# Attention heads of a four-layer block: projections emptied by one ScalarE copy and rotated from SBUF, one row of maxima, a third bank for maxima, another order of the pieces

## The chip, the cores and the metric

The kernel runs on one core of one Trainium2 chip. The metric is the device time of one execution in microseconds, lower is better. Times are medians of whole executions; the profile comes from one further execution. The core has TensorE (PE: matmuls; PEld is its loading of weights), VectorE (DVE), ScalarE (ACT), GpSimd (POOL) and SyncE (SP: issues DMAs), each with its own queue that is worked off in order. They meet through semaphores.

## The reference, cut to what matters

The program adds four layers to an input of two batches of 1024 tokens. The change lies in the first, the attention. Per batch there are 16 heads of 96 query and key features (32 without position, 64 rotated by position) and value width 32. Each head attends three times: to keys made from a latent (`a1`, causal), to 64 selected tokens (`a2`), and to keys projected from the tokens themselves (`a3`, causal). The three results are mixed with gates:

```
def _rope(x, cos, sin):
    x1, x2 = jnp.split(x, 2, axis=-1)
    return jnp.concatenate([x1 * c - x2 * s, x1 * s + x2 * c], axis=-1)
...
q = jnp.concatenate([q_nope, q_rope], axis=-1)
k1 = jnp.concatenate([k_nope, jnp.broadcast_to(k_rope, ...)], axis=-1)
ks = jnp.concatenate([ks[..., :NOPE], _rope(ks[..., NOPE:], cos, sin)], axis=-1)
kw = jnp.concatenate([kw[..., :NOPE], _rope(kw[..., NOPE:], cos, sin)], axis=-1)
a1 = _attn(q, k1, v1, causal=True)
a2 = _attn(q, ks, vs, causal=False)
a3 = _attn(q, kw, vw, causal=True)
out = g[:, 0] * a1 + g[:, 1] * a2 + g[:, 2] * a3
```

Softmax is made stable with a maximum per query; any value near the maximum will do, since it cancels.

## The kernel before

`attention_heads` runs once per batch. A head is a period of 13 **units** (`UNITS`), u = 0 to 12; the loop takes two heads per turn. A unit holds the scores of one block of 128 keys for 512 queries: units 0 to 3 are the first half of the queries, 4 to 11 the second (`HALF0` = 4), 12 the selected tokens (`SEL`). Each unit has two chunks of scores (`win` and `lat` keys, or the two halves for `SEL`), each of three float16 matmuls (high by high, high by low, low by high parts) into one of three banks `ps_s`; ScalarE takes the exponential into `prob` (L938). Three units later (`PV_LAG` = 3) `times_values` multiplies with the values and with ones in `ps_a` (L1203), for the selected tokens in `ps_b` (L1196).

Between these, TensorE prepares the **next** head. What shares the one bank `ps_q` is listed in `USES`, by unit: the six pieces of the next head (two halves each of the queries `q`, the token keys `win`, the latent keys `lat`), the rows of maxima (`max`), and the transposes that close a head (`pair` for the two halves, `sel`). Each use waits until the use before has been read out of `ps_q`. For a piece the readers are: ScalarE, which copies the 32 unrotated rows into `raw` (L957); VectorE, which does the rotation with three operations straight from `ps_q` (L1032, L1034, L1036); GpSimd, which adds both parts (L895), casts to float16 (L898) and subtracts for the low part (L900), and then signals `made`. `raw` and `rot` have two buffers, so piece j waits for `made` of piece j-2.

The maxima of the next head need its pieces (`NEEDS`). There are 26 per head: TensorE computes a block of scores into one of two banks `ps_m` (L1177, L1171) and VectorE reduces it (L1053, L1058 with the causal mask, L1063). `MAX_AT` gives which ones are issued in which unit: 3, 2, 2, 2, 4, 4, 4 and 5 in units 5, 6, 7, 8, 10, 11, 12 and 0. They are transposed into rows (L1120) and written beside the query features as two float16 rows, high by ScalarE (L960), low by VectorE (L1042), so that the matmul of scores subtracts them. `finish` (L991 to L1003) divides and adds a head's results into `o_tok`.

In each unit TensorE issues: first chunk of scores, a maximum, second chunk, a maximum, the use of `ps_q`, a third maximum, the product with the values, further maxima. VectorE takes: two maxima, its part of the use, the rest of the maxima. ScalarE takes: copies of `ps_a` or `ps_b` due in this unit (`COPY_A`, `COPY_B`), the unit's exponentials, its part of the use.

## Time and profile before

| | before |
|---|---|
| median of 3 runs | 4897.45 us (4892.45 to 4909.82) |
| the profiled execution | 4903.55 us, span 4901.8 us |
| TensorE busy | 4311.6 us (88%) |
| VectorE busy | 3130.3 us (64%) |
| ScalarE busy | 1903.9 us (39%) |
| GpSimd busy | 638.4 us (13%) |
| heads of the first batch | 518.8 to 1288 us of the span |
| heads of the second batch | 1399.5 to 2153 us |

How to read it: a row of the timeline has start, duration, engine, line, operation, output and inputs, and in brackets the idle time of that engine before it and what ended it. Matmul ends are modelled and overlap, so a matmul's cost is seen from start to start. The granted clock is the TensorE clock as a share of full speed. The rest of the program (layers before and after the heads) is not touched by the change.

### The profile page before, as it was taken

What the parts mean: (1) busy time and instruction counts of PE and PEld (TensorE: products, weight loads), DVE (VectorE), ACT (ScalarE), POOL (GpSimd) and SP (SyncE); (2) the same over time, 40 slices, a digit from 0 to 9 for tenths busy, and PEclk for the clock granted to TensorE, in tenths of its full rate; (3) what the DMA queues carried; (4) which work ended last, traced back from release to release, by engine and by line L of the source; (5) the groups of instructions that cost most, each with busy time, mean ns of one, the idle gap of its engine ahead of it and who ended that gap; (6) DMA issues with size and microseconds to landing.
All of it is one profiled execution on the core that took longest, in us unless ns stands there. A gap on an engine that the chain in (4) does not pass through costs nothing. (4 is left out here: it accounts for less than half of the span.)

```text
span 4901.8 us, 189947 instructions
## 1 busy us (share of the span) xinstructions
PE 4311.6 (88%) x75384; PEld 2987.7 (61%) x75384; DVE 3130.3 (64%) x17296; ACT 1903.9 (39%) x6735; POOL 638.4 (13%) x715
## 2 busy tenths in 40 slices
PE   8965889898879898876999999999999999997668
PEld 5622333333323333335889889888989888987346
DVE  5645555555245555544888788878878878886341
ACT  4411333333323334342444444444444444443121
POOL 0000333333033333323000000000000000000002
PEclk9986899999989999995555555555555555555769
DMA  2100000000000000010000000000000000000024
GB/s 70 35 28 7 4 4 4 3 4 2 21 3 5 2 3 2 2 46 2 4 4 4 5 4 4 4 5 4 4 5 4 4 5 4 4 4 3 14 93 114
DMA packets 52909, 66.91 MB, mean 14 GB/s; under 512 B 22185, under 2 KB 44721, under 8 KB 52110
## 3 DMA queue, kind: packets, MB, share of 16 engines
q1 hardware_dynamic: 47706, 51.51, 3.3%
q8 instruction: 558, 9.14, 0.8%
q0 software_dynamic: 3072, 4.26, 0.5%
q14 instruction: 241, 1.97, 0.1%
q10 hardware_dynamic: 1332, 0.02, 0.0%
HBM read 49.42 MB, written 6.36 MB: 11 GB/s over the span
## 5 line engine op out<-in xcount | busy, mean ns | idle before, releaser
L938 ACT ACTIVATE prob<-ps_s 128x512 f32<-128x512 f32 (+4 forms) x832 | 408.0, 499 | 635.7 <-PE ps_s L1154 617.8
L1616 PEld LDWEIGHTS ps_lstm<-hp,wh 128*128 128x128 f16 x12276 | 414.7, 106 | 265.1 <-DVE hp L1855 237.7
L1616 PE MATMUL ps_lstm<-hp,wh 128*128 128x2 f16 x12276 | 491.5, 167 | 92.2 <-DVE hp L1855 29.8
L1616 PE MATMUL ps_sru<-hp,wr 128*128 128x2 f16 x12276 | 469.6, 165 | 32.6 <-DVE hp L1876 32.6
L1710 ACT ACTIVATE gates<-pre 128x12 f32<-128x12 f32 x1024 | 219.2, 214 | 717.7 <-DVE pre L1754 717.7
L1622 PE MATMUL ps_sru<-hp,wr 128*128 128x4 f16 x12276 | 470.0, 166 | 3.9 <-DVE hp L1827 3.9
L1622 PE MATMUL ps_lstm<-hp,wh 128*128 128x4 f16 x12276 | 469.9, 166 | 0.0
L1616 PEld LDWEIGHTS ps_sru<-hp,wr 128*128 128x128 f16 x12276 | 406.5, 104 | 36.4 <-DVE hp L1876 36.4
L1622 PEld LDWEIGHTS ps_sru<-hp,wr 128*128 128x128 f16 x12276 | 406.5, 104 | 4.4 <-DVE hp L1827 4.4
L1622 PEld LDWEIGHTS ps_lstm<-hp,wh 128*128 128x128 f16 x12276 | 406.5, 104 | 0.0
L895 POOL TENSOR_TENSOR raw<-raw,rot 64x512 f32<-64x512 f32 x128 | 161.4, 1261 | 1466.2 <-DVE rot L1036 1455.5
L1203 PE MATMUL ps_a<-prob,v_head 128*32 128x512 f32 (+3 forms) x1536 | 322.0, 499 | 0.1
L1203 PE MATMUL ps_a<-prob,ones 128*32 128x512 f32 (+3 forms) x1536 | 322.1, 499 | 0.0
L1734 POOL COPY h2T<-ring 128x64 f32 (+1 forms) x64 | 15.2, 238 | 2300.2 <-DVEq L1839 2095.6
L1715 ACT ACTIVATE th<-cells 128x4 f32<-128x4 f32 x1024 | 210.5, 206 | 258.2 <-DVE cells L1848 258.2
L1722 ACT ACTIVATE th<-gates 128x4 f32<-128x4 f32 x1024 | 211.8, 207 | 254.8 <-DVE gates L1861 254.8
L1058 DVE CUSTOM_DVE_ANT_0 masked<-ps_m,strip 128x128 f32<-128x128 f32 (+3 forms) x512 | 245.6, 488 | 78.8 <-PE ps_m L1177 70.8
L1754 DVE TENSOR_REDUCE pre<-ps_lstm 128x12 f32<-128x24 f32 x1024 | 186.9, 182 | 130.8 <-PE ps_lstm L1622 56.9
L1622 PE MATMUL ps_lstm_o<-hp,wh 128*128 128x4 f16 x4092 | 251.7, 166 | 0.0
L1616 PE MATMUL ps_lstm_o<-hp,wh 128*128 128x2 f16 x4092 | 250.6, 165 | 0.0
L1719 ACT ACTIVATE gates<-pre 128x12 f32<-128x12 f32 x1024 | 223.0, 218 | 42.0 <-DVE pre L1754 42.0
L1063 DVE TENSOR_REDUCE row_max<-ps_m 128x1 f32<-128x512 f32 x256 | 176.6, 690 | 84.3 <-PE ps_m L1177 84.3
(450 smaller groups left out, 10469.0 us busy)
## 6 DMA issues: line engine op xcount, KB each, us to landing
ex_w<-in_fc_dram SPq DMA_DIRECT2D x16, 1024.0 KB
moe_w<-in_ew_dram SPq DMA_DIRECT2D x8, 1024.0 KB, 6.0
wk<-in_w_wink_dram SPq DMA_DIRECT2D x32, 96.0 KB, 2.0
rows_scratch<-rows SPq DMA_DIRECT2D x1, 2112.0 KB, 7.8
xT<-in_xT_dram SPq DMA_DIRECT2D x2, 1024.0 KB, 9.1
moe_w<-in_sw_dram SPq DMA_DIRECT2D x2, 1024.0 KB, 9.4
x_res<-in_xT_dram SPq DMA_DIRECT2D x2, 1024.0 KB, 6.4
out_dram<-base_rows SPq DMA_DIRECT2D x1, 2048.0 KB, 7.5
```

What stands on the lines that cost most here:

```text
L895: pool.tensor_tensor(src[0:ROPE, :], src[0:ROPE, :], rot[j % 2][:], ALU.add).then_inc(pool_step, 1)
L938: act.activation(prob[SLOT_OF[c]][0:rows, 0:n], ps_s[BANK_OF[c]][0:rows, 0:n], ACT.Exp, scale=SCALE / QK_SCALE ** 2).then_inc(exp_done, 1)
L1058: v.tensor_tensor_reduce(masked[j % 2][:, 0:n], bank[:, 0:n], k.strip[:, BANK - n:BANK], 1.0, LOWEST, ALU.add, ALU.max, top[par][:, qi, ki ...
L1063: v.tensor_reduce(top[par][:, qi, kind, span:span + 1], bank[:, 0:n], AX_X, ALU.max).then_inc(max_read, 1)
L1203: mm = pe.matmul(ps_a[(2 * j + kind) * VH:(2 * j + kind + 1) * VH, cols], values, probs[kind][:, 0:n], start=(kb == 0), stop=last)
L1616: pe.matmul(ps[:, s, 1, place[c], :], w2[:, q, c * P:(c + 1) * P], hp[:, q, 0, :], start=False, stop=False, skip_group_check=True)
L1622: mm = pe.matmul(ps[:, s, :, place[c], :], w1[:, q, c * P:(c + 1) * P], hp[:, q, :, :], start=False, stop=True, skip_group_check=True)
L1710: act.activation(g1[:, :, :, 1].rearrange("p g n -> p (g n)"), pre1[:], ACT.Sigmoid, scale=1.0 / PRE_SCALE).then_inc(gates1_ready, 1)
L1715: act.activation(th1[:], cells1[1 - s % 2][:, 1:].rearrange("p (n u) -> p n u", u=2)[:, :, 0], ACT.Tanh, scale=2.0).then_inc(th1_ready, 1)
L1719: act.activation(gates2, pre2[:].rearrange("p (g n) -> p g n", g=3), ACT.Sigmoid, scale=1.0 / PRE_SCALE).then_inc(gates2_ready, 1)
L1722: act.activation(th2[:], cell2[:, :, 2], ACT.Tanh, scale=2.0).then_inc(th2_ready, 1)
L1754: return v.tensor_reduce(out[:], ps[:, s].rearrange("p a c b -> p (c b) a"), AX_X, ALU.add)
```

## The change

1. **Pieces.** ScalarE copies all 96 rows of a `q` or `win` piece from `ps_q` to `raw`; this frees the bank. VectorE (`rotate`) makes the two products with the sine (`rot`) and one with the cosine (`straight`, new) from `raw` in SBUF; GpSimd adds `straight` and `rot` into `raw` and goes on as before.
2. **One row of maxima.** Only the float16 row written by ScalarE is kept; VectorE's second row goes, and the matmul of high keys by low queries has 96 rows instead of 99.
3. **Banks.** `ps_b` goes; the selected tokens' products use `ps_a` too, which is copied three times per head into `closed`. `ps_m` has three banks.
4. **Order.** Pieces in units 0, 2, 3, 4, 5, 6; rows of maxima in units 1 and 10; transposes in 7, 8 and 9. Maxima: one in unit 3, three each in units 5 to 12, one in unit 0. In a unit VectorE takes two maxima, a `finish`, the third maximum, the rotation.
5. **Waits.** A use of `ps_q` waits for one reader, ScalarE (`act_read`) or `finish` (`turned`). The period after the last head runs to unit 8 instead of 5.

```
-    USES = {0: ("q", 0), 1: ("win", 0), 2: ("max", 1), 3: ("lat", 0), 4: ("pair", 1), 5: ("sel", 0), 6: ("q", 1),
-            7: ("win", 1), 8: ("pair", 0), 9: ("lat", 1), 11: ("max", 0)}
+    USES = {0: ("q", 0), 1: ("max", 1), 2: ("win", 0), 3: ("lat", 0), 4: ("q", 1), 5: ("win", 1), 6: ("lat", 1),
+            7: ("pair", 1), 8: ("sel", 0), 9: ("pair", 0), 10: ("max", 0)}
+    AT = {use: u for u, use in USES.items()}
...
-    COPY_A = {2: (-1, 1), HALF0 + PV_LAG: (0, 0)}
-    COPY_B = 3
+    NA = len(BY_ACT)
+    MBANKS = 3
+    COPY_AT = {2: (-1, 1), 3: (-1, 2), 7: (0, 0)}
+    PV_OF = (HALF0, SEL, UNITS)
+    CLOSING = (("pair", 0), ("pair", 1), ("sel", 0))
...
-    MAX_AT = {5: (0, 3, 1), 6: (3, 5, 1), 7: (5, 7, 1), 8: (7, 9, 1), 10: (9, 13, 1), 11: (13, 17, 1), 12: (17, 21, 1),
-              0: (21, 26, 0)}
+    MAX_AT = {3: (0, 1), 5: (1, 4), 6: (4, 7), 7: (7, 10), 8: (10, 13), 9: (13, 16), 10: (16, 19), 11: (19, 22),
+              12: (22, 25), 0: (25, 26)}
...
-            for u in range(6):
+            for u in range(AT["sel", 0] + 1):
...
-                        pool.tensor_tensor(src[0:ROPE, :], src[0:ROPE, :], rot[j % 2][:], ALU.add).then_inc(pool_step, 1)
+                        wait_alone(pool, roped, head * NR + ROPES.index(use) + 1, passed)
+                        pool.tensor_tensor(src[0:ROPE, :], straight[j % 2][:], rot[j % 2][:], ALU.add).then_inc(pool_step, 1)
...
-                        act.mul(raw[j % 2][ROPE:QK, :], ps_q[ROPE:QK, :], QK_SCALE).then_inc(act_read, 1)
+                        rows = slice(ROPE if kind == "lat" else 0, QK)
+                        act.mul(raw[j % 2][rows, :], ps_q[rows, :], QK_SCALE).then_inc(act_read, 1)
...
-                            v.scalar_tensor_tensor(out=raw[j % 2][0:ROPE, :], in0=ps_q[0:ROPE, :], scalar=QK_SCALE, in1=cos,
-                                                   op0=ALU.mult, op1=ALU.mult)
...
-                            v.scalar_tensor_tensor(out=qT[par][1][MROW, cols], in0=ps_q[MROW, :], scalar=-1.0 / MAX_UNIT,
-                                                   in1=qT[par][0][MROW, cols], op0=ALU.mult, op1=ALU.subtract
-                                                   ).then_inc(dve_read, 1)
...
+                    for j in maxes[2:]:
+                        reduce_max(i, hd, u, j)
+                    if use in ROPES and there(i, hd, 1):
+                        rotate(i, hd, u, use)
+
+                def rotate(i, hd, u, use):
+
+                    head, j = head_of(i, hd, 1), PIECES.index(use)
+                    cols = slice(use[1] * BANK, (use[1] + 1) * BANK)
+                    a, z = slice(0, HR), slice(HR, ROPE)
+                    x, turn = raw[j % 2], rot[j % 2]
+                    cos, sin = k.cos[:, cols], k.sin[:, cols]
+                    wait_alone(v, act_read, head * NA + act_uses_before(u) + 1, passed)
+                    v.tensor_tensor(turn[a], x[z, :], sin[z], ALU.mult)
+                    v.tensor_tensor(turn[z], x[a, :], sin[a], ALU.mult)
+                    v.tensor_tensor(straight[j % 2][:], x[0:ROPE, :], cos, ALU.mult).then_inc(roped, 1)
...
-                        rows = QK if x else QKM
+                        rows = QK if x + y else QKM
...
-                    if not (isinstance(i, int) and head * NM + j < 2):
-                        wait_alone(pe, max_read, head * NM + j - 1, passed)
-                    bank = ps_m[j % 2]
+                    if not (isinstance(i, int) and head == 0 and j < MBANKS):
+                        wait_alone(pe, max_read, head * NM + j - (1 if j < NM % MBANKS else MBANKS - 1), passed)
+                    bank = ps_m[j % MBANKS]
...
-                    if u in (0, HALF0) and not (isinstance(i, int) and 2 * head + half == 0):
-                        wait_alone(pe, a_copied, 2 * head + half, passed)
-                    if u == SEL and not (isinstance(i, int) and head == 0):
-                        wait_alone(pe, b_copied, head, passed)
+                    which = {0: 0, HALF0: 1, SEL: 2}.get(u)
+                    if which is not None and not (isinstance(i, int) and head == 0 and which == 0):
+                        wait_alone(pe, a_copied, NF * head + which, passed)
...
-                    if len(maxes) > 2:
-                        row_maxima(i, hd, u, maxes[2])
...
-                    for j in maxes[3:]:
+                    for j in maxes[2:]:
                         row_maxima(i, hd, u, j)
```

## Rows read from the trace of the kernel before

**Rows 1.** Stretches: length; PE, PEld, DVE, ACT, POOL busy us; granted clock; DMA.
```profile
565.20:1255.27 690.07, 617.65 (x3838) 238.25 (x3837) 381.89 (x967) 266.11 (x518) 229.79 (x252) 0.97 0.01 3
1445.78:2119.09 673.31, 602.21 (x3837) 233.71 (x3836) 381.98 (x967) 266.17 (x518) 229.84 (x252) 0.99 0.01 3
1642.29:1880.03 237.74, 212.21 (x1371) 82.49 (x1371) 136.31 (x346) 95.04 (x185) 82.09 (x90) 1.00 0.01 3
```

**Rows 2.** TensorE's waits from 1642.29 to 1880.03: total us, times, longest us.
```profile
PE ps_m L1177 <- DVE row_max L1058: 9.9, 7, 1.9
PE ps_q L1120 <- DVE rot L1036: 6.4, 5, 1.3
PE ps_s L1154 <- issue: 2.7, 5, 0.8
PE ps_q L1110 <- DVE rot L1036: 2.2, 5, 0.4
PE ps_m L1177 <- DVE row_max L1063: 2.1, 5, 0.4
```

**Rows 3.** Timeline where one head ends: start, us, operation, idle before it.
```profile
919.16 0.38 PE L1177 MATMUL ps_m<-k_lat_hi,qT_hi 96*128 96x512 f16 x1 [1.96 <-DVE row_max L1058]
...
920.73 3.38 PE L1110 MATMUL ps_q<-yT,wk 128*96 128x512 f32 x4
```

**Rows 4.** Stretch right behind it, columns as in group 1.
```profile
921.00:922.50 1.50, 1.50 (x3) 0.36 (x3) 0.00 (x0) 0.49 (x1) 0.97 (x1) 0.50 0.00 0
```

**Rows 5.** Timeline of TensorE at full clock.
```profile
929.31 1.01 PE L1113 MATMUL ps_q<-ckv,wd 32*32 32x512 f32 x2
...
930.25 0.62 PE L1203 MATMUL ps_a<-prob,v_head 128*32 128x512 f32 x2
...
931.25 0.39 PE L1154 MATMUL ps_s<-qT_hi,k_win_hi 99*128 99x512 f16 x1
...
932.56 0.60 PE L1129 MATMUL ps_q<-eye,pair_rows 128*128 128x128 f32 x4
...
942.24 1.93 PE L1110 MATMUL ps_q<-yT,wk 128*96 128x512 f32 x4 [0.44 <-DVE rot L1036]
```

**Rows 6.** Groups by line, 1642.29 to 1880.03: busy us, mean ns, idle before.
```profile
L957 ACT ACTIVATE raw<-ps_q 32x512 f32<-32x512 f32 x30 | 17.6, 588 | 25.1 <-PE ps_q L1110 14.7 <-PE ps_q L1107 6.2 <-PE ps_q L1113 4.2
L922 ACT COPY pair_rows<-ps_a 128x512 f32<-128x512 f32 x10 | 5.9, 586 | 0.4
...
L1058 DVE CUSTOM_DVE_ANT_0 masked<-ps_m,strip 128x384 f32<-128x384 f32 (+1 forms) x81 | 38.9, 489 | 10.6 <-PE ps_m L1177 9.4
...
L995 DVE TENSOR_TENSOR o_part<-ps_q,share 128x256 f32<-128x256 f32 x15 | 6.4, 424 | 2.2
...
L1001 DVE TENSOR_TENSOR o_tok<-o_tok,o_part 128x256 f32 x5 | 2.1, 425 | 0.9 <-DVE o_part L995 0.5
```

**Rows 7.** Single lines over the whole span: duration in ns min/median/max.
```profile
L1032 DVE SCALAR_TENSOR_TENSOR raw<-ps_q,cos x128: 671/683/684, 480.7 to 2104.8; 64x512 f32<-64x512 f32 x128
...
L993 DVE TENSOR_TENSOR share<-share,mixes x96: 166/167/417, 554.7 to 2158.1; 128x8 f32<-128x8 f32 x96
...
L1003 DVE TENSOR_TENSOR o_tok<-o_part x64: 291/294/744, 555.8 to 2156.8; 128x128 f32 x48, 128x128 f32<-128x128 f32 x16
...
L895 POOL TENSOR_TENSOR raw<-raw,rot x128: 1252/1259/1277, 483.1 to 2107.1; 64x512 f32<-64x512 f32 x128
```

**Rows 8.** Timeline of VectorE and GpSimd side by side.
```profile
948.01 0.61 POOL L898 CAST k_win_hi<-raw 96x512 f16<-96x512 f32 x1 [0.17 <-POOL raw L895]
...
948.22 0.42 DVE L993 TENSOR_TENSOR share<-share,mixes 128x8 f32<-128x8 f32 x1
...
948.80 1.15 POOL L900 TENSOR_TENSOR k_win_lo<-raw,k_win_hi 96x512 f16<-96x512 f32 x1 [0.18 <-POOL k_win_hi L898]
...
949.46 0.64 DVE L1003 TENSOR_TENSOR o_tok<-o_part 128x128 f32 x1 [0.25 <-DVE o_part L995]
```

**Rows 9.** Stretch, columns as in group 1: start of the first batch.
```profile
479.28:518.77 39.49, 23.33 (x52) 6.38 (x53) 18.93 (x46) 4.12 (x7) 16.37 (x18) 0.55 0.02 4
```

More of the change, by code:

```diff
@@ L783, in attention_heads @@
         rot = [sb(f"rot{j}", [ROPE, BANK]) for j in range(2)]
+        straight = [sb(f"straight{j}", [ROPE, BANK]) for j in range(2)]
         prob = [sb(f"prob{j}", [P, BANK]) for j in range(SLOTS)]
@@ L790, in attention_heads @@
         part = sb("o_part", [P, 4, 2, VH])
-        masked = [sb(f"masked{j}", [P, BANK]) for j in range(2)]
+        masked = [sb(f"masked{j}", [P, BANK]) for j in range(MBANKS)]
         ps_s = [ps(f"ps_s{j}") for j in range(BANKS)]
-        ps_m = [ps(f"ps_m{j}") for j in range(2)]
-        ps_a, ps_b, ps_q = ps("ps_a"), ps("ps_b"), ps("ps_q")
+        ps_m = [ps(f"ps_m{j}") for j in range(MBANKS)]
+        ps_a, ps_q = ps("ps_a"), ps("ps_q")
         def s_(name):
@@ L834, in act_uses_before, with closings_before, maxima @@
             return sum(1 for w, use in USES.items() if w < u and use in BY_ACT)
-        def dve_uses_before(u):
-            return sum(1 for w, use in USES.items() if w < u and use in BY_DVE)
+        def closings_before(u):
+            return sum(1 for w, use in USES.items() if w < u and use in CLOSING)
+        def maxima(i, hd, u):
+            return list(range(*MAX_AT[u])) if u in MAX_AT and there(i, hd, 1 if u else 0) else []
         def head_of(i, hd, ahead):
@@ L915, in unit @@
                     period = head_of(i, hd, 1)
-                    if u in COPY_A and there(i, hd, COPY_A[u][0]):
-                        ahead, half = COPY_A[u]
+                    if u in COPY_AT and there(i, hd, COPY_AT[u][0]):
+                        ahead, which = COPY_AT[u]
                         head = head_of(i, hd, ahead)
-                        wait_alone(act, pv_done, head * UNITS + (HALF0, SEL)[half], passed)
-                        if not (isinstance(i, int) and head == 0 and half == 0):
-                            wait_alone(act, use_mm, (period - 1 + (1 - half)) * NU + use_index((4, 8)[half]) + 1, passed)
-                        act.copy(sA[:], ps_a[:]).then_inc(a_copied, 1)
-                    if u == COPY_B and there(i, hd, -1):
-                        head = head_of(i, hd, -1)
-                        wait_alone(act, pv_done, (head + 1) * UNITS, passed)
+                        wait_alone(act, pv_done, head * UNITS + PV_OF[which], passed)
                         if not (isinstance(i, int) and head == 0):
-                            wait_alone(act, use_mm, (period - 1) * NU + use_index(5) + 1, passed)
-                        act.copy(sB[:], ps_b[:]).then_inc(b_copied, 1)
+                            wait_alone(act, use_mm, (period - 1) * NU + use_index(AT[CLOSING[which]]) + 1, passed)
+                        act.copy(closed[which][:], ps_a[:]).then_inc(a_copied, 1)
                     if there(i, hd):
@@ L1006, in unit @@
                 def unit(i, hd, u):
-                    maxes = list(range(*MAX_AT[u][0:2])) if u in MAX_AT and there(i, hd, MAX_AT[u][2]) else []
+                    maxes = maxima(i, hd, u)
                     for j in maxes[:2]:
                         reduce_max(i, hd, u, j)
-                    evacuate(i, hd, u)
+                    use = USES.get(u)
+                    if use in CLOSING:
+                        ahead = AHEAD[use]
+                        if there(i, hd, ahead):
+                            finish(i, hd, ahead, u, CLOSING.index(use))
+                        else:
+                            v.wait_ge(turned, head_of(i, hd, 1) * NF + closings_before(u))
+                            v.sem_inc(turned, 1)
@@ L1122, in use_bank @@
                     else:
-                        src = sA if kind == "pair" else sB
-                        if kind == "pair":
-                            wait_alone(pe, a_copied, 2 * head + half + 1, passed)
-                        else:
-                            wait_alone(pe, b_copied, head + 1, passed)
+                        which = CLOSING.index(use)
+                        src = closed[which]
+                        wait_alone(pe, a_copied, NF * head + which + 1, passed)
                         for t in range(4):
@@ L1207, in unit @@
                 def unit(i, hd, u):
-                    maxes = list(range(*MAX_AT[u][0:2])) if u in MAX_AT and there(i, hd, MAX_AT[u][2]) else []
+                    maxes = maxima(i, hd, u)
                     for which in range(2):
@@ L1215, in unit @@
                         use_bank(i, hd, u)
-                    if len(maxes) > 2:
-                        row_maxima(i, hd, u, maxes[2])
-                    ahead, w = (0, u - PV_LAG) if u >= PV_LAG else (-1, u - PV_LAG + UNITS)
-                    if there(i, hd, ahead):
-                        times_values(i, hd, ahead, w)
-                    for j in maxes[3:]:
+                    for later, w in PV_AT.get(u, ()):
+                        if there(i, hd, -later):
+                            times_values(i, hd, -later, w)
+                    for j in maxes[2:]:
                         row_maxima(i, hd, u, j)
```

79 lines of the change are left out of this document (27 added, 52 removed).

## The prediction

> **What bounds the kernel now.** I read the page's slices first: TensorE is the busiest engine of the head loop, about nine tenths, so the question is what fills the last tenth. Then the stretches: 14 periods of the first batch take 690.07 us, 49.29 each; 14 of the second 673.31, 48.09 each; five heads in which the clock stayed at 1.00 take 237.74, 47.55 each, and TensorE is busy for 212.21 of them, 42.44 per head [rows 1]. VectorE is busy 136.31/5 = 27.3 us per head, ScalarE 19.0, GpSimd 16.4 [rows 1]: no engine but TensorE is near its limit, so what is lost is lost in waits. TensorE's waits in those five heads name one engine: maxima behind the release of a bank of `ps_m` 9.9 + 2.1 us, the rows of maxima and the window projection behind the rotation (L1036) 6.4 + 2.2, and 2.7 that the profile puts to no releaser [rows 2]. VectorE's part is 20.6 us, **4.12 us per head**.
>
> At the head's end one sees why: the rotation of q sits in VectorE's queue in front of maxima that TensorE has already computed, both banks are full, and TensorE stands for 1.96 us [rows 3]. A second cost hangs on it. In the next stretch the granted clock is 0.50, which is the lower of its two levels, and the window projection there takes 3.38 us [rows 3, 4] where it takes 1.93 at full clock [rows 5]. Heads of the first batch are 49.29 - 47.55 = 1.74 us longer than those at full clock, of the second 0.54: 15 x (1.74 + 0.54) = 34 us in all.
>
> **The change part by part.**
>
> *Waits taken away.* Maxima are issued three per unit instead of up to five, with three banks; a bank is needed again one whole unit later instead of one maximum later. Rows of maxima and window projection wait for ScalarE's copy alone, not for three rotations. If VectorE's waits go and the clock stays up, a head takes 47.55 - 4.12 = 43.43 us. 15 heads of each batch have a successor to prepare (the last has none of this work): 15 x (49.29 - 43.43) + 15 x (48.09 - 43.43) = 87.9 + 69.9 = **157.8 us**. The clock's share of it, 34 us, is sure only if no long gap stays; I count 28 of it, 6 less.
>
> *Work that changes place.* ScalarE's copy has 96 rows instead of 32 and costs the same: 588 ns on 32 partitions, 586 on 128 [rows 6]. The second row of maxima, two VectorE operations per head, goes: work of an engine that is idle for over 40% of these heads [rows 1]; its worth is in the waits already counted. The three rotating operations read SBUF twice instead of PSUM and SBUF. At 256 columns these two forms cost 424 and 425 ns [rows 6], so at 512 I keep the 683 ns of today [rows 7]; three take 2.07 us with the gaps. The Trainium skill ("VectorE: DVE Perf Modes", section on the TRN2 errata) gives an SBUF source 62 cycles less than a PSUM one, an estimate of 0.2 us for a rotation; the trace's pair shows no such difference and would win.
>
> *A cost that the change brings: GpSimd.* An operation with two SBUF inputs on VectorE is held while GpSimd works. L993, of 167 ns alone, starts 0.21 us into a GpSimd cast and ends 0.01 after it; L1003, of 294 ns alone, starts 0.66 us into a subtraction and takes 640 [rows 7, 8]. Of 64 L1003 rows 30 are of 630 to 740 ns, and each of the 30 ends 0.15 us behind the GpSimd row that it overlaps. The present rotation, PSUM and SBUF, was never held: 671 to 684 ns in 128 rows [rows 7]. The Trainium skill ("SBUF — State Buffer", section "SBUF: two separate sides") says that the port pair shared by the two engines is locked for a whole instruction, by whoever comes first; that speaks against this change, and the trace shows VectorE's half of it, while no GpSimd row is longer than its kin (L895: 1252 to 1277 [rows 7]).
>
> *Where it bites.* From the rows a unit can be put together: 512 columns of scores 1.31 us, a latent projection 0.94 (q taken as the same), a product with the values 1.00 (0.79, 0.57, 0.35 for fewer columns, estimated by columns), a window projection 1.93 [rows 5], a maximum 0.22. Zero is the start of unit 4. The window piece of unit 2 is rotated by about -0.9, GpSimd (1.26 + 0.61 + 1.15 with gaps, 3.4 us [rows 7, 8]) has it done at 2.6 and the latent piece (cast and subtraction, 2.0) at 4.6. q's second half is projected by 2.3, copied by 3.1 (ScalarE also waits for the 2.6, as the piece two before frees its buffer; the exponentials of that unit are ahead of it, and three score banks cover it) and rotated from 3.2, in the middle of GpSimd's work: held for about 1.0, done at 6.3. Maxima 1 and 2 (0.57 each: 489 [rows 6] and the read of the accumulator) follow, then 3, issued at the end of unit 5 at 7.5; the window piece of unit 5 is rotated from 8.4, while GpSimd subtracts q until 9.7; held about 1.1, done at 11.5; maximum 4 is read at 12.2. TensorE wants that bank at 11.4 (unit 6 starts at 7.5 and takes 3.2, then half the scores). **A new wait of some 0.8 us per head**; nothing if the rotations are not held (0.3 us to spare), and 4.5 if each is held for all the GpSimd work queued by then (1.8 + 3.0 less the 0.3). I take 0.8 as TensorE's own rows, with all overlaps as they fall, give it: 30 x 0.8 = 24 us; both ends are kept.
>
> *Smaller steps.* `ps_a` now takes the selected rows too: their product waits for the copy of the second half, and the next head's first product for the copy of the selected rows (0.586 each [rows 6]). In unit 2 the copy is done 1.7 us early, in unit 3 about 1.0 (scores, one maximum and the latent projection lie between): nothing, and up to 0.6 per head if ScalarE is late. Queued behind it on ScalarE are the exponentials; three banks of scores cover them. The DMAs of the weights leave earlier (behind unit 6's piece instead of unit 9's) for a head after next: nothing. `win` and `lat` in front of unit 7 leave the transposes in three units in a row, each waiting for VectorE's `turned`: a unit's three maxima and one finish take about 3.3 us, a unit 3.4; it fits, barely. Start of a batch: 39.49 us [rows 9], with GpSimd busy for 16.37 of it; now the pieces come in a row, GpSimd runs through, and six to eight maxima follow; by the same working about 33 us: -6 each, -12 (between 0 and -9 each). End of a batch: three more empty units and a copy of 0.59 in the path: +1.5 each, +3.
>
> **The sum** against the profiled execution, 4903.55 us: -157.8 + 6 + 24 - 12 + 3 = -137 gives 4767. The median of the runs shown, 4897.45, lies 6.1 under that execution: **4761 us**.
>
> **The rivals.**
> *A. No new wait at all.* GpSimd and the rotations miss each other, as the spare 0.3 us allows. For it: 16.4 us of GpSimd work in 43 us. Against it: in units 4 and 5 the two engines work on neighbouring pieces. -157.8 - 18 + 3 = -173: 4731, and 4725 by the median. The gaps without a releaser, 2.7/5 = 0.54 per head, could go as well with the shorter chains of semaphores: another 16, 4709.
> *B. The rotations are held for everything.* 4.5 us per head: -157.8 + 135 + 6 - 12 + 3 = -26, 4872 by the median. Against it: GpSimd must wait for a VectorE operation in no row of today.
> *C. Slower.* As B, in units 4 to 7, and the 4.5 us stand in one place in front of maximum 7: longer than the 1.96 that preceded a fall of the clock, so every head pays 1.74 at the lower clock. 30 x (4.5 + 1.74) = 187 against 157.8 + 12 - 3 = 167: 20 us slower, 4917. It decides from (167 / 30) = 5.6 us per head on.
> *D. It doesn't do what it says.* `ps_q` is one bank for pieces, rows and transposes, and `ps_a` has three turns instead of two; the waits would only move from `row_max` to `turned` and `a_copied`, and the time stay within 0.3%: 4897. Against it: each of these turns has 0.4 us or more to spare in the working above.
>
> **How the numbers follow.** My forecast (a new wait of 0.3 to 2 us per head) 0.52, A 0.27, B 0.11, C 0.05, D 0.05. The range is 4702 to 4840: from just under A's lower time to a hold of 3.4 us per head (30 x 2.6 more than counted). What is left out lies above, C, D and most of B, a little under 2 in 10. Faster by over 0.3% (about what a measurement of this kernel can tell from no change): forecast, A and B, 0.90; within: 0.05; slower: 0.05.
>
> **What would show it.** Right: in the waits, TensorE's waits for `row_max` fall from 12.0 us in five heads to under 5 and those for the rotation vanish; a head at full clock takes 43 to 45 us; the granted clock of both batches reads 0.99 or more; VectorE's rotating rows have a median near 690 ns and a maximum well over 1 us, those in units 4 and 5, each ending with a GpSimd row. A shows rotating rows all near 690. B and C show GpSimd rows over 1.4 us and a wait of several us at one maximum per head. D shows waits at the transposes or at the first product of a head. The forecast is wrong if heads take over 46.5 us at full clock, or if the start of a batch becomes longer than 40 us.

## The result, and the profile after

| | before | after |
|---|---|---|
| median (4 runs each) | 4897.01 us (4892.45 to 4909.82) | 4713.17 us (4709.62 to 4725.35) |
| ratio, 95% interval | | 0.9625 (0.960 to 0.965) |
| the profiled execution | 4903.55 us, span 4901.8 us | 4714.94 us, span 4713.2 us |
| TensorE busy | 4311.6 us | 4244.3 us |

The change saves 184 us by the medians and 188.6 between the two profiled executions; 137 were predicted, and 4761 us. The time lies inside the range and below the likeliest value. 165 us of the saving lie in 28 heads, 14 of each batch, which can be compared row by row; the rest lies in the starts, the first heads and the ends. From one first score of the selected tokens to the next (that is one head), the first two rows below answer to the first two of [rows 1], the third to its third (two heads at full clock); the fourth, the start of the first batch, to [rows 9]. Columns as there: stretch, length; PE, PEld, DVE, ACT, POOL busy us; granted clock; DMA.

```profile
551.61:1148.45 596.84, 581.21 (x3838) 234.38 (x3837) 381.08 (x938) 265.79 (x518) 241.76 (x252) 0.98 0.01 3
1327.57:1929.42 601.85, 583.53 (x3837) 233.81 (x3836) 378.44 (x938) 266.35 (x518) 238.87 (x252) 0.98 0.01 4
551.61:635.40 83.79, 81.60 (x549) 33.01 (x548) 53.93 (x134) 37.83 (x74) 34.34 (x36) 1.00 0.02 5
...
478.20:512.42 34.22, 23.30 (x55) 6.68 (x56) 21.32 (x49) 4.13 (x7) 16.94 (x18) 0.60 0.02 5
```

A head takes 596.84/14 = 42.63 us in the first batch (49.29 before), 42.99 in the second (48.09), 41.90 at full clock (47.55). The first batch starts 39.49 - 34.22 = 5.3 us sooner.

TensorE's waits, first batch (551.61 to 1148.45), then second (1327.57 to 1929.42): total us, times, longest us. They answer to [rows 2].

```profile
PE ps_m L1170 <- DVE row_max L1052: 15.0, 14, 1.1
...
PE ps_m L1170 <- DVE row_max L1052: 12.0, 14, 1.1
PE ps_m L1164 <- POOL qT_lo L910: 4.5, 5, 0.9
PE ps_q L1117 <- DVE row_max L1062: 1.4, 5, 0.3
```

All waits for the rotation are gone and so are the gaps without a releaser. One wait per head is left, 15.0/14 = 1.07 us in the first batch, and it is new. In five heads of the second batch there are two more, of 0.9 and 0.3 us, and in four of these the new one is 0.4. The timeline of VectorE, TensorE and GpSimd around the first one (start, duration) shows where it comes from; it answers to [rows 3] and [rows 8].

```profile
574.79 0.95 POOL L908 CAST qT_hi<-raw 96x512 f16<-96x512 f32 x1 [0.17 <-POOL raw L905]
575.93 1.38 POOL L910 TENSOR_TENSOR qT_lo<-raw,qT_hi 96x512 f16<-96x512 f32 x1 [0.18 <-POOL qT_hi L908]
...
574.59 0.68 DVE L1036 TENSOR_TENSOR rot<-raw,sin 32x512 f32<-32x512 f32 x1
575.29 1.00 DVE L1037 TENSOR_TENSOR rot<-raw,sin 32x512 f32<-32x512 f32 x1
576.30 1.55 DVE L1038 TENSOR_TENSOR straight<-raw,cos 64x512 f32<-64x512 f32 x1
577.78 0.68 DVE L1052 CUSTOM_DVE_ANT_0 masked<-ps_m,strip 128x512 f32<-128x512 f32 x1
...
576.98 0.38 PE L1147 MATMUL ps_s<-qT_lo,k_win_hi 96*128 96x512 f16 x1
577.20 0.38 PE L1147 MATMUL ps_s<-qT_hi,k_win_lo 96*128 96x512 f16 x1
578.61 0.32 PE L1170 MATMUL ps_m<-k_lat_hi,qT_hi 96*128 96x384 f16 x1 [1.04 <-DVE row_max L1052]
```

The second window rotation takes from 574.59 to 577.85, 3.26 us where three free operations take 2.07: L1037 and L1038 are held and end 0.55 us behind GpSimd's cast and subtraction, and GpSimd's own two rows are lengthened too (0.95 and 1.38 instead of 0.61 and 1.15). Maximum 4, the masked one of 512 columns, is therefore read only at 577.78, and TensorE stands in front of maximum 7 until its bank is free.

The waits of 0.9 us in the second batch (`L1164`) begin elsewhere. In each of the five heads VectorE stands for 2.4 to 2.6 us in front of the last maximum of unit 0, and the profile gives no releaser for it. The first query rotation, GpSimd's low part and TensorE's next maximum are then late one after the other. What VectorE stands for there stays open. The first of the five heads:

```profile
1460.08 0.69 DVE L1052 CUSTOM_DVE_ANT_0 masked<-ps_m,strip 128x512 f32<-128x512 f32 x1 [2.52 <-issue]
...
1467.32 0.29 PE L1164 MATMUL ps_m<-selK_hi,qT_hi 96*128 x4 [0.89 <-POOL qT_lo L910]
```

The rotation and GpSimd's rows over 14 heads of the first batch (busy us, mean ns, idle before) answer to [rows 7], where L1032 had 683 ns and no GpSimd row was longer than its kin:

```profile
L1037 DVE TENSOR_TENSOR rot<-raw,sin 32x512 f32<-32x512 f32 x56 | 58.1, 1037 | 0.8
L1038 DVE TENSOR_TENSOR straight<-raw,cos 64x512 f32<-64x512 f32 x56 | 45.2, 807 | 0.8
L1036 DVE TENSOR_TENSOR rot<-raw,sin 32x512 f32<-32x512 f32 x56 | 40.4, 722 | 123.0 <-ACT raw L962 122.5
L910 POOL TENSOR_TENSOR k_lat_lo<-raw,k_lat_hi 32x512 f16<-32x512 f32 x28 | 37.2, 1328 | 5.1 <-POOL k_lat_hi L908 5.1
L910 POOL TENSOR_TENSOR qT_lo<-raw,qT_hi 96x512 f16<-96x512 f32 x28 | 35.5, 1267 | 5.0 <-POOL qT_hi L908 5.0
L910 POOL TENSOR_TENSOR k_win_lo<-raw,k_win_hi 96x512 f16<-96x512 f32 x28 | 32.3, 1155 | 5.0 <-POOL k_win_hi L908 5.0
```

And behind some of these waits the clock still falls, as in [rows 3, 4]. The wait at one of them, in the timeline:

```profile
833.66 0.32 PE L1170 MATMUL ps_m<-k_lat_hi,qT_hi 96*128 96x384 f16 x1 [1.03 <-DVE row_max L1052]
```

and a stretch behind it, columns as above, with the granted clock at 0.50 (1.2 of 2.4 GHz):

```profile
834.50:836.00 1.50, 1.50 (x7) 0.93 (x5) 0.60 (x3) 0.60 (x1) 1.31 (x2) 0.50 0.00 0
```

Read in stretches of about 1 us through each head, the clock is at 0.50 for some 3.4 us at a time, which costs 1.7 us; before, 16 of the 28 heads had such falls, after the change 10 of 28. Of these ten, six begin at the new wait in front of maximum 7, and four 0.9 to 2.3 us behind a wait of 0.9 us for GpSimd's low part.

So a head can be taken apart into three parts that are read and one that is left over: its length; the waits that are listed; what the clock takes (one minus the granted share, summed over the 1-us stretches); and the rest, in which TensorE works or stands in ways that no wait row shows. Means over 14 heads of each batch, first / second, in us. The waits are added up head by head from tenths, so 1.04 stands for the 1.07 above. The kernels below the first two are those of the experiments; time saved is (1 - ratio) x 4897.

| kernel | saved | head | listed waits | lost to the clock | rest | heads with a fall, of 28 |
|---|---|---|---|---|---|---|
| before | - | 49.29 / 48.09 | 4.89 / 4.80 | 1.71 / 0.61 | 42.7 / 42.7 | 16 |
| after | 184 | 42.63 / 42.99 | 1.04 / 1.26 | 0.73 / 0.85 | 40.9 / 40.9 | 10 |
| two banks | 53 | 46.73 / 46.91 | 2.79 / 3.09 | 2.44 / 2.07 | 41.5 / 41.8 | 23 |
| old order | 204 | 41.82 / 42.28 | 0.76 / 1.13 | 0 / 0 | 41.1 / 41.2 | 0 |
| rotation from PSUM | 128 | 43.98 / 44.42 | 2.25 / 2.64 | 0.97 / 1.10 | 40.8 / 40.7 | 13 |
| old order, two banks | 128 | 44.05 / 44.30 | 1.95 / 2.06 | 0 / 0 | 42.1 / 42.2 | 0 |
| old order, rotation from PSUM | 144 | 43.15 / 43.90 | 1.95 / 2.44 | 0 / 0.12 | 41.2 / 41.3 | 1 |
| short subtraction | 256 | 40.49 / 40.73 | 0 / 0.09 | 0 / 0 | 40.5 / 40.6 | 0 |
| two maxima later | 162 | 43.37 / 43.65 | 1.39 / 1.57 | 0.97 / 1.10 | 41.0 / 41.0 | 15 |
| one maximum later | 196 | 41.54 / 42.37 | 0.43 / 0.82 | 0 / 0.49 | 41.1 / 41.1 | 2 |
| longer wait | 142 | 44.07 / 44.26 | 1.59 / 1.92 | 1.58 / 1.46 | 40.9 / 40.9 | 22 |
| old order, pair late | 219 | 41.04 / 41.53 | 0.06 / 0.46 | 0 / 0 | 41.0 / 41.1 | 0 |

### The profile page after: what moved, and what is told of

Read it like the earlier page. It is cut to its first block and busy times, and to the rows that moved or that the text cites. A ratio compares the mean times of both kernels' runs of the same rounds, so it can differ in the third digit from the quotient of the medians.

```text
span 4713.2 us, 188859 instructions
## 1 busy us (share of the span) xinstructions
PE 4244.3 (90%) x75384; PEld 2980.9 (63%) x75384; DVE 3124.9 (66%) x17232; ACT 1903.5 (40%) x6735; POOL 661.4 (14%) x715
## 5 line engine op out<-in xcount | busy, mean ns | idle before, releaser
L1195 PE MATMUL ps_a<-prob,ones 128*32 128x512 f32 (+3 forms) x1536 | 351.3, 506 | 0.0
L905 POOL TENSOR_TENSOR raw<-straight,rot 64x512 f32<-64x512 f32 x128 | 161.5, 1262 | 1276.8 <-DVE straight L1038 1276.8
L1036 DVE TENSOR_TENSOR rot<-raw,sin 32x512 f32<-32x512 f32 x128 | 100.6, 786 | 279.5 <-ACT raw L962 273.8
```

The lines of the kernel that those rows point to most:

```text
L905: pool.tensor_tensor(src[0:ROPE, :], straight[j % 2][:], rot[j % 2][:], ALU.add).then_inc(pool_step, 1)
L1036: v.tensor_tensor(turn[a], x[z, :], sin[z], ALU.mult)
L1195: mm = pe.matmul(ps_a[(2 * j + kind) * VH:(2 * j + kind + 1) * VH, cols], values, probs[kind][:, 0:n], start=(kb == 0), stop=last)
```

## The experiments

Theory: the gain is waits for VectorE taken away; emptying by ScalarE takes away those of the rotation, the third bank those of the maxima, the new order helps both; what is left is the hold between VectorE and GpSimd, one wait per head, and the falls of the clock that begin in it (the traces show this of six falls in ten). Rivals: one part does it all; VectorE's order, not the hold, makes the wait; the clock falls whatever the waits.

### Which part gives the gain

**Two banks for the maxima.**

```
-    MBANKS = 3
+    MBANKS = 2
```

> The changed kernel with two banks for the row maxima in place of three, nothing else. In the changed kernel's trace VectorE works without a pause from about 573 to 591 us (behind it lie the second window rotation and the maxima of units 5 to 9), and TensorE waits once a head, 1.07 us, for the bank of maximum 4. Theory: a head costs TensorE 40.85 us from start to start, plus its listed waits, plus about 1.7 us for each fall of the clock. With two banks it may run one maximum (0.7 us of VectorE) less far ahead, at each of some four places where VectorE is behind: listed waits of 2.5 to 4 us a head instead of 1.07, heads of 43.5 to 46 us, 60 to 130 us longer than the changed kernel, so 4775 to 4845. Rival 1, the third bank is worth nothing since the order alone ended the old waits: within 15 us of the changed kernel. Rival 2, the third bank alone ended the old waits: heads as before, 4880 or more.

Measured: 4853.67 us (4852.04 to 4853.96), ratio 0.9891 (0.9874 to 0.9907). Without the third bank 53 us are left of 184: it is worth 130 us under the new order, the upper end of what the theory gave. With three banks TensorE waits once a head, with two 3.6 times in the first batch, up to 2.0 us long; its waits there:

```profile
PE ps_m L1170 <- DVE row_max L1052: 29.6, 26, 2.0
PE ps_m L1170 <- DVE row_max L1057: 8.2, 19, 0.5
```

Listed waits explain 1.8 of the 4.0 us a head; 1.5 more go to the clock (23 heads of 28 with a fall), and 0.7 are in the rest.

**The old order** with the rotation from SBUF and three banks.

```
+    USES = {0: ("q", 0), 1: ("win", 0), 2: ("max", 1), 3: ("lat", 0), 4: ("pair", 1), 5: ("sel", 0), 6: ("q", 1),
+            7: ("win", 1), 8: ("pair", 0), 9: ("lat", 1), 11: ("max", 0)}
+    MAX_AT = {5: (0, 3), 6: (3, 5), 7: (5, 7), 8: (7, 9), 10: (9, 13), 11: (13, 17), 12: (17, 21), 0: (21, 26)}
```

> The changed kernel with the old order of pieces, maxima and closings over the units (second query piece in unit 6, second window piece in unit 7, four maxima each in units 10 to 12 and five in the next unit 0); the rotation from SBUF, the three banks and the shorter operand stay. Theory: the rotation waits of before (9.5 us in five heads with their issue rows) stay away since the bank of projections is freed by ScalarE, but the waits for row maxima partly come back, since four maxima in one unit outrun VectorE even with three banks: 1 to 2 us a head in the places of before, heads of 42.5 to 44.5 us, 0 to 60 us longer than the changed kernel: 4715 to 4790. Rival 1, the order does most of the gain: 4800 to 4860. Rival 2, the order is worth nothing or costs (its own new wait of 1.07 us a head goes): 4680 to 4710.

Measured: 4700.5 us (4696.27 to 4706.79), ratio 0.9584 (0.9567 to 0.9601): 20 us **better** than the change as it was made. Rival 2 holds, and the theory falls: three banks let TensorE run far enough ahead even with four and five maxima in a unit. Fourteen heads of the first batch, and below them TensorE's one wait there that comes in every head:

```profile
555.85:1141.34 585.49, 572.38 (x3838) 230.40 (x3838) 388.25 (x938) 265.68 (x518) 253.46 (x252) 1.00 0.01 3
```

```profile
PE ps_q L1109 <- DVE o_part L999: 10.3, 14, 0.7
```

The one wait of 0.74 us is another one: the second latent piece waits for VectorE's closing. The rotation is held here too (rows up to 1676 ns), with no maximum of unit 6 or 7 behind it that TensorE is short of. No head has a fall.

**Rotation from PSUM**, in the new order with three banks.

```
-                        rows = slice(ROPE if kind == "lat" else 0, QK)
+                        rows = slice(ROPE, QK)
...
-                    v.tensor_tensor(turn[a], x[z, :], sin[z], ALU.mult)
+                    v.scalar_tensor_tensor(out=turn[a], in0=ps_q[z, :], scalar=QK_SCALE, in1=sin[z],
+                                           op0=ALU.mult, op1=ALU.mult)
...
+                        if there(i, hd, 1):
+                            wait_alone(pe, roped, period * NR + sum(1 for w, s in USES.items() if w < u and s in ROPES), passed)
```

In this edit VectorE also rotates before the third maximum of the unit instead of behind it, as the kernel before did.

> The changed kernel with its order and three banks, but VectorE rotates from the bank of projections again and that bank is free only once both ScalarE and VectorE have read it; ScalarE copies 32 rows instead of 96. Theory: no VectorE operation has two SBUF operands in the rotation any more, so the rotating rows go back to 683 ns with a spread under 30 ns and GpSimd's to 1259 and 606 ns, and the 1.07 us wait for maximum 4 shrinks; against that, the next use of the bank (units 1, 3, 5 and 6) waits for about 2.2 us of rotation, hidden for most of it by the unit's other matmuls: 1 to 2 us a head, as before. Heads of 42.5 to 44 us, 4710 to 4760. Rival 1, emptying the bank by one copy is most of the gain: 4800 or more. Rival 2, holding each other costs more than the rotation waits did: under 4700.

Measured: 4776.15 us (4769.76 to 4782.79), ratio 0.9738 (0.9719 to 0.9757), 55 us more than the change; the theory gave 0 to 50. The hold is gone, as it said, and the old waits are back. Groups by line (busy us, mean ns, idle before), then TensorE's waits, first batch:

```profile
L1043 DVE SCALAR_TENSOR_TENSOR straight<-ps_q,cos 64x512 f32<-64x512 f32 x56 | 38.2, 683 | 0.8
L911 POOL TENSOR_TENSOR k_lat_lo<-raw,k_lat_hi 32x512 f16<-32x512 f32 x28 | 32.2, 1151 | 5.1 <-POOL k_lat_hi L909 5.1
```

```profile
PE ps_q L1125 <- DVE straight L1043: 21.3, 14, 3.0
PE ps_q L1118 <- DVE straight L1043: 10.0, 14, 0.8
```

The rotating rows are at 683 ns again and GpSimd's at 1151: without two SBUF operands on VectorE there is no hold. The waits for the rotation, 31.3/14 = 2.2 us a head, and the clock cost more than the hold did; VectorE's other order is in this price.

**One part alone, in the old order.** Two banks with the rotation from SBUF (the old order above and `MBANKS = 2`), and three banks with the rotation from PSUM (the old order above and the edit just shown).

> The old order and two banks for the maxima, with the emptying by ScalarE and the rotation from SBUF: this part of the change nearly alone. If the three parts added up as the first runs have them (third bank 127 us under the new order, emptying about 50, new order costing 13 to 26), this would be some 127 us above the old order with three banks, 4810 to 4820 against a before of 4897. Theory: less of the gain is left here, since under two banks TensorE stands for the maxima of units 10 to 12 as before (9.9 and 2.1 us in five heads) and only the rotation waits go (8.6 us in five heads, 52 in 30, and the issue rows beside them): 4810 to 4850. Rival, TensorE only gets earlier to the wait for a bank of maxima and gains nothing: 4880 or more.

> The old order and three banks for the maxima, with VectorE still rotating from the bank of projections: the third bank nearly alone. By addition of the first runs 4735 to 4745 against a before of 4897. Theory: the row-maximum waits of before go (12 us in five heads listed, and about as much again that the modelled ends of the matmuls hide), the rotation waits stay at 1.7 us a head or grow a little, heads of 42.5 to 44 us: 4735 to 4790. Rival, with the maxima out of the way VectorE comes to the rotations just as late and the waits change their name: 4850 or more.

Measured: the rotation from SBUF alone 4775.61 us (4771.24 to 4784.04), ratio 0.9739 (0.9723 to 0.9755); the bank alone 4753.46 us (4749.14 to 4764.85), ratio 0.9705 (0.9686 to 0.9724). The first is 34 us better than its best expectation, the second is where it was expected. Under the old order, then: the rotation saves 128 us, the bank 144, both 204. They don't add up, and the waits show one reason: TensorE waited 12.0 us in five heads for banks of `ps_m` before [rows 2], 2.4 a head, and with the rotation from SBUF alone only 1.0 a head, although that kernel has two banks too. The line of its first 14 heads:

```profile
PE ps_m L1169 <- DVE row_max L1051: 13.7, 35, 0.7
```

Its VectorE rotates behind all maxima of the unit instead of behind two of them, so the emptying and this order are not told apart. Another reason stands untested: both kernels hold the one row of maxima and the `ps_a` that takes the selected rows too, and no run has these parts by themselves, so what they save is counted in 128 and in 144. With the new order on top: the rotation alone 53 instead of 128, the bank alone 128 instead of 144, both 184 instead of 204. The new order costs in all three, in the 28 heads 74, 19 and 21 us.

### What the wait that is left costs

**A longer wait.** The old order has one wait of 0.74 us a head and a clock of 1.00; one more VectorE operation lengthens it.

```
+                    if use == ("pair", 0):
+                        v.tensor_copy(spare[hd % 2][:], k.strip[:])
```

> The old order with SBUF rotation and three banks, in whose first batch TensorE waits once a head for 0.74 us and the granted clock stays at 1.00, with one more VectorE copy of 128x512 ahead of the first closing, which lengthens that wait and nothing else. It measures by itself what a longer wait costs: its own length, or that and a fall of the clock. Theory: the wait grows to 1.1 to 1.5 us and the clock now falls to 0.50 behind it in a good part of the heads, 1.7 us lost each time, as in the changed kernel: heads of 42.2 to 44 us, 30 us or more above the old order, 4715 to 4760 against a before of 4897. Rival, a wait costs its own length and the falls of the changed kernel have another cause: granted clock 1.00 in the first batch, heads of 42.1 to 42.5 us, 4697 to 4712.

Measured: 4765.3 us (4759.31 to 4767.49), ratio 0.9711 (0.9687 to 0.9736), 62 us more than without the copy (59 in the 28 heads). Fourteen heads of the first batch, and the wait in them:

```profile
556.83:1173.77 616.94, 592.86 (x3837) 236.20 (x3837) 401.89 (x952) 266.05 (x518) 249.23 (x252) 0.96 0.01 3
```

```profile
PE ps_q L1112 <- DVE o_part L1000: 21.9, 14, 1.8
```

The wait went from 0.74 to 1.56 us, and the clock from 1.00 to 0.96: 22 heads of 28 have a fall now, none had before; each begins within 2.3 us behind the wait. Of 2.1 us a head 0.8 are the wait and 1.5 the clock (the rest is 0.2 shorter). So the longer wait costs two and a half times its growth, and here a wait alone brought falls like those of the changed kernel. Length isn't all of it: with the bank alone every head has a wait of 1.3 to 1.4 us and one head of 28 has a fall, and the five heads of [rows 2] each have a wait of 1.9 us and none. What else decides stays open. Many short waits don't bring it: two banks in the old order have up to five waits a head, none over 0.75 us, and no fall.

**GpSimd's subtraction cut short**, in the changed kernel.

```
-                    pool.tensor_tensor(lo, src[rows, :], hi, ALU.subtract).then_inc(made, 1)
+                    pool.tensor_tensor(lo[:, 0:64], src[rows, 0:64], hi[:, 0:64], ALU.subtract).then_inc(made, 1)
```

> The changed kernel with GpSimd's subtraction that makes the low halves cut from 512 to 64 columns (it leaves out the rest of the low halves, which are zeros put there once at the start of a batch). It takes away most of the two-input work on GpSimd that VectorE's rotation collides with; TensorE's work is the same. Theory: the second window rotation, which ends 1.2 us late in the changed kernel because GpSimd's subtraction holds it, is then done in about 2.1 us, VectorE reads maximum 4 that much earlier, and the wait of 1.07 us a head goes to under 0.3; the falls of the clock in the heads go with it: heads of 40.9 to 41.3 us, 4655 to 4690 against a before of 4897 (a few us for the zeros included). Rival 1, VectorE is late by its order alone (rotation ahead of the maxima) and the wait stays at 0.7 us or more: 4700 to 4715. Rival 2, GpSimd's adding, which stays, holds the rotation just as long: the rows of the rotation keep a mean over 800 ns, and the time stays too.

Measured: 4652.58 us (4641.98 to 4661.66), ratio 0.9478 (0.9452 to 0.9503), 72 us less than the changed kernel by the ratios, 61 in the 28 heads. Fourteen heads of the first batch, and one rotating operation over the whole span (minimum, median, maximum ns):

```profile
548.39:1115.30 566.91, 566.91 (x3838) 230.79 (x3837) 350.16 (x938) 266.14 (x518) 159.78 (x252) 1.00 0.01 3
```

```profile
L1041 DVE TENSOR_TENSOR rot<-raw,sin x128: 680/680/699, 482.0 to 1858.7; 32x512 f32<-32x512 f32 x128
```

No wait, no fall, no idle time: 566.91 us busy of 566.91. Order and bank are those of the change, so VectorE's order alone doesn't make the wait; rivals 1 and 2 fall. The edit does two things at once, it takes away the hold and makes GpSimd quicker; that the hold is enough for the wait is read from the timeline above, where it delays maximum 4 by 1.19 us in front of a wait of 1.04, and is not shown by a run of its own.

**The maxima moved.** Two kernels that move the maximum in front of which TensorE waits, first by two places, then by one.

```
+    MAX_AT = {3: (0, 1), 5: (1, 4), 6: (4, 6), 7: (6, 8), 8: (8, 11), 9: (11, 14), 10: (14, 17), 11: (17, 20),
+              12: (20, 23), 0: (23, 26)}
```

> The changed kernel with two maxima moved on: units 6 and 7 have two each instead of three, the next unit 0 three instead of one. Theory: maximum 7 waits for the bank of maximum 4, which VectorE reads 3.2 us late because the second window rotation stands ahead of it; with maximum 7 half a unit or more later that wait goes (1.07 us a head, 32 us in 30 heads) and with it most falls of the clock, which begin in that wait (10 in the trace, 1.7 to 3.4 us each, 22 us): heads of 40.9 to 41.5 us, 4655 to 4690. Rival 1, VectorE is behind in the whole stretch and the wait moves on to a later maximum: within 10 us of 4713. Rival 2, three maxima in unit 0 delay the second row of maxima of unit 1 (the last maximum, the pairwise maximum and then the row): a wait at unit 1 or at the second half of the scores, 4720 or more.

```
+    MAX_AT = {3: (0, 1), 5: (1, 4), 6: (4, 6), 7: (6, 9), 8: (9, 12), 9: (12, 15), 10: (15, 18), 11: (18, 21),
+              12: (21, 25), 0: (25, 26)}
```

> The changed kernel with one maximum fewer in unit 6: from there on each maximum is one place later, and unit 12 has four; unit 0 keeps its one, so the first query rotation isn't delayed as it was with three maxima there. Theory: the wait of 1.07 us a head for the bank of maximum 4 goes, and the falls of the clock that begin in it; no wait takes its place but perhaps 0.3 us in unit 12: heads of 40.9 to 41.4 us, 30 times 0.8 to 1 us and some 20 us of clock, 4655 to 4685 against a before of 4897. Rival 1, VectorE is behind by then at every place, and a wait of about 1 us turns up at maximum 8 to 13: 4700 to 4720. Rival 2, the clock falls without that wait too: 4680 to 4690.

Measured: by two places 4748.63 us (4735.93 to 4753.78), ratio 0.9669 (0.965 to 0.9689), slower than the change. By one place 4708.67 us (4699.54 to 4711.28), ratio 0.9599 (0.9582 to 0.9617): 13 us faster by the ratios, whose intervals overlap, so no difference is shown; 28 to 58 were expected. The first one's waits, first batch:

```profile
PE ps_m L1164 <- POOL qT_lo L910: 11.9, 14, 0.9
```

With three maxima in unit 0 VectorE comes late to the first query rotation, GpSimd late to the low part, and maximum 0 in unit 3 waits 0.85 us for that: neither rival had named this one. The wait that rival 2 did name, at the row of maxima of unit 1, is there too, 0.25 us a head in the first batch and 0.53 in the second. The second kernel comes near what was expected in the heads (41.5 us, clock 1.00 in the first batch; 42.4 in the second, which keeps the waits of 0.9 us): 24 us less in the 28 heads. It gives most of that back elsewhere. Between the batches there is a stage in which the values of the second batch are made, with 48 matmuls (`L1074`, `L1076`) that neither edit touches. The changed kernel there, from the first of them to the last:

```profile
1218.11:1250.36 32.25, 26.76 (x48) 8.46 (x48) 4.84 (x7) 5.96 (x9) 0.00 (x0) 0.92 0.02 4
```

and this one:

```profile
1203.30:1251.88 48.58, 43.10 (x48) 12.67 (x48) 4.84 (x7) 5.95 (x9) 0.00 (x0) 0.54 0.01 3
```

The same matmuls take 16.3 us longer at the lower clock. From the last unit of the first batch's last head to that of the second batch's first head this kernel takes 165.4 us instead of 148.8, so this stage is nearly all of the difference; without it the gain would lie at the lower edge of what was expected.

The other profiled executions have the same split. These 48 matmuls take 32 to 33 us in the changed kernel, the old order, the rotation from PSUM, the bank alone and the better version below; 35 before; 38 with the longer wait; 43 with two banks; 46 with two maxima later; and 49 with the rotation alone, the short subtraction and one maximum later. So a time saved in the table holds up to 16 us of this stage, and kernels are better compared by their heads.

### A better version

**The old order with the pair late**: the second latent piece in unit 8, the first closing in unit 9, so that nothing waits right behind a closing that VectorE takes late.

```
+    USES = {0: ("q", 0), 1: ("win", 0), 2: ("max", 1), 3: ("lat", 0), 4: ("pair", 1), 5: ("sel", 0), 6: ("q", 1),
+            7: ("win", 1), 8: ("lat", 1), 9: ("pair", 0), 11: ("max", 0)}
```

> The changed kernel with the old order, in which the second latent piece comes in unit 8 and the first closing in unit 9, before a unit without a use. With the old order alone TensorE waited once a head, 0.74 us, at the second latent piece for VectorE's closing in unit 8, which stood behind a held rotation and two maxima. Theory: that wait goes and none takes its place: heads of 41.0 to 41.2 us with no fall of the clock, 20 us less than the old order, 4660 to 4675 against a before of 4897. Rival, ScalarE then has to wait with the second latent piece for GpSimd to be done with the second query piece, late by GpSimd's held operations, and exponentials behind it come late: a wait for probabilities in units 8 to 9, 4690 or more.

Measured: 4681.62 us (4674.05 to 4685.72), ratio 0.9553 (0.9537 to 0.9569), faster than both kernels: 219 us less than before, 35 less than the change, though 7 more than expected. The wait of 0.74 us is gone:

```profile
552.83:1127.33 574.50, 571.77 (x3837) 230.28 (x3837) 393.67 (x938) 265.86 (x518) 252.39 (x252) 1.00 0.01 3
```

## Why the prediction was right, and where it was off

Predicted were 137 us, measured 188.6 between the profiled executions. By its own terms:

- **Waits taken away: the mechanism right, the floor too high.** "47.55 - 4.12 = 43.43" took the listed waits off the head and all that was left as work. In the runs what is left is 40.9 in the changed kernel, and 40.49 where TensorE never stands (the short subtraction, all of it busy). The error is in taking all that is not a listed wait for work: TensorE's busy time, 42.44 a head [rows 1], holds standing time too. With as many matmuls per head (274) it is 40.80 after, 81.60/2. A matmul of 512 columns has a row of 0.38 us, and the next may start 0.22 later, as at 576.98 and 577.20 above; before the wait at 578.61 the row is drawn to its full length, so the wait is listed as 1.04 where TensorE stood for 1.19. If the 27 waits of [rows 2] are each short by so much, that is 0.16 x 27 / 5 = 0.9 us a head; the gaps without a releaser, 0.54, which the sum left in, went too; the other 1.1 must be waits too short to be listed, which is a difference and not read from a row. The table's rest shows it kernel by kernel: 42.7 with 6.5 listed waits a head, 42.1 with four, 40.9 with one. The term was 43.43 - 40.87 = 2.56 us a head, or 77 us, too small. The prediction read start-to-start times from [rows 5] for its units and did not use them for this sum.
- **The clock: too much saved.** 28 of 34 us were counted as saved, on the view that only a long gap brings a fall. The wait is 1.04 long, 10 heads have a fall, and 0.73 and 0.85 us are lost per head: 15 x (0.73 + 0.85) = 24 are left where 6 were counted, 18 too few. Four of the ten falls come behind the wait of 0.9 us in the second batch, which the prediction did not have.
- **The new wait: right in place, cause and nearly in size.** Maximum 7 in unit 7, for the bank of maximum 4, behind a window rotation held by GpSimd's subtraction: 0.8 predicted, 1.07 measured in the first batch and 1.3 in the second with some that were not named (a low part late by GpSimd, 4.5 us in five heads, behind VectorE's stand of 2.5 us). 30 x 1.17 = 35 instead of 24. The short subtraction shows the worth of all waits and falls together, with a quicker GpSimd: 72 us. It is also where a reason of the prediction fell: GpSimd is held as well. The page "SBUF — State Buffer" of the Trainium skill, section "SBUF: two separate sides", says that whoever comes first locks the shared ports; the prediction had only VectorE's half in its trace, and the changed kernel's rows (1328 and 1267 ns against 1151 and 1155) agree with the page in both directions.
- **Work that changes place: right.** ScalarE's copy of 96 rows has 592 ns, that of 32 rows 588; a rotating operation that is not held 680 to 684, whether it reads PSUM or SBUF. The estimate from the Trainium skill's figures on PSUM and SBUF sources ("VectorE: DVE Perf Modes", section on the TRN2 errata) was 0.2 us less for a rotation; no row shows that.
- **Order: its cost unseen.** Costed at nothing but the hold. The runs of the same kernel in the old order save 20 us more (204 against 184), so the order brought a loss that the other two parts cover; 21 us of it show in the 28 heads.
- **Starts and ends: right.** 34.22 instead of 39.49 and 34.8 instead of 39.5 us at the starts, -10 in all for -12; the ends +1.0 and +1.8 for +1.5 each.

Taken together: 77 for the floor, less 18 for the clock, less 11 for the waits, less 2 for starts, gives 46 of the 51.6 us by which the sum was short. Of the rest 1.1 lie ahead of the first batch, 1.5 in the last head of each batch together (31.07 us before, 30.33 after), which the prediction took as unchanged, and 2.4 in the first heads, which became shorter than the mean.

Of what it said would show: the rotation's waits vanished, the rotating rows have medians of 680 to 684 and a maximum of 1576 ns, held mostly in units 4 and 5. The waits for `row_max` fell to 5.4 us in five heads in the first batch and 4.3 in the second, where under 5 was said. One sign of B and C showed as well, GpSimd rows over 1.4 us (up to 1.51), but not the wait of several us. Heads of 43 to 45 us at full clock were wrong (41.7 to 42.2 in all but one), and a clock of 0.99 or more (0.98 in both batches). Rival A, no new wait, gave nearly the measured time (4709) for a wrong reason: there is a wait, and the gain it leaves is larger.

## What to carry to other kernels

Take an engine's work from start to start of its instructions in a stretch without waits, not from its busy time: here the listed waits, 4.9 us a head, stood for 6.7 that could go. Where a change has several parts, each is worth running alone: the kernels with the bank and the emptying made the gain, and the new order between them cost 20 us. And a wait of about a microsecond in front of TensorE can cost more than its length: lengthening one by 0.8 us cost 2.1, with the clock that fell behind it. It need not, as the bank alone shows.

## What the runs showed of the hardware

- VectorE and GpSimd hold each other where VectorE reads two SBUF operands: rows of 680 ns grow to 1576 at the most, GpSimd's cast of 606 (q) to 0.95 us in the timeline and 742 in the mean, its subtraction of 1151 (latent keys) to 1328 in the mean. One PSUM operand on VectorE, and both are free (683 and 1151).
- A wait of 0.74 us in each of 28 heads brought no fall of the clock. Waits of 1.0 to 1.1 us brought one in 6 heads and waits of 0.9 us in 4 more, in the changed kernel; waits of 1.5 to 1.8 us in 22 heads and of 0.9 us (once 0.6) in 15, in two others. Waits of 1.3 to 1.4 us in 28 heads of another kernel brought one, and those of 1.9 us in the five heads of [rows 2] none. Each fall takes 1.7 us or a multiple.
- The clock can stay low through a stage: the same 48 matmuls between the batches took 32.25 us at 0.92 in one kernel and 48.58 at 0.54 in another, which differ only in the place of some maxima. What decides it was not tried.
- VectorE stood for 2.4 to 2.6 us without a releaser in five heads of the second batch and in none of the first, and TensorE's next waits followed from it. Its cause stays open.
